# Second attention: every softmax tile turned in blocks by VectorE, with one crossed tile instead of two

## What was changed

All eight tiles of a pair are turned by VectorE in blocks, so the two TensorE turns and the two ScalarE copies of each pair, with their PSUM bank and buffers, are gone. `blocks` and `crossed` hold 8 tiles instead of 6, so a strip is 4 KB a partition instead of 3 KB. `crossed` is held once instead of twice: the crossing of a pair waits until the values product of the pair before is done, where it waited for the one before that. The values product runs over four whole key tiles for either head.

```diff
-        WIDTH = TB + TB // 2
+        WIDTH = 2 * TB
...
-        pT = [sb(f"pT{n}", [P, TB, TB // 2, P]) for n in two]
         blocks = [sb(f"blocks{n}", [P, STRIPS, TB, WIDTH, BLK]) for n in two]
-        crossed = [sb(f"crossed{n}", [P, STRIPS, TB, WIDTH, BLK]) for n in two]
+        crossed = sb("crossed", [P, STRIPS, TB, WIDTH, BLK])
...
             def cross(b, n):
 
                 wait(sp, blocked, b, WIDTH * (n + 1))
-                since(sp, av_done, b, n - 1)
+                since(sp, av_done, b, n)
...
                 wait(pool, blocked, b, WIDTH * (n + 1))
-                since(pool, av_done, b, n - 1)
+                since(pool, av_done, b, n)
...
-            def turn(b, k):
-                wait(pe, p_ready, b, 2 * k + 1)
-                since(pe, pT_ready, b, k // 2)
-                for kt in range(TB):
-                    last = nc.tensor.transpose(p_ps[:, kt * P:(kt + 1) * P],
-                                               tile[(b * NS + k) % RING][0][:, kt * P:(kt + 1) * P], g["ident"][:, :])
-                last.then_inc(pT_ps.sem, 1)
-
...
                 for kt in range(TB):
-                    last = nc.tensor.matmul(o_ps[own(1), :], v[:, kt, (h + 1) * DH:(h + 2) * DH], strips(n, kt)[:, 0:TB, :, :],
-                                            start=(kt == 0), stop=(kt == TB - 1), skip_group_check=True)
-                    odd = kt // 2
-                    for c in (2 * (kt % 2), 2 * (kt % 2) + 1):
-                        part = pT[n % 2][:, c, :, :] if odd else strips(n, c)[:, TB:WIDTH, :, :]
-                        last = nc.tensor.matmul(alternate(o_ps, odd), v[:, c, h * DH:(h + 1) * DH], part,
-                                                start=(c == 0), stop=(c == TB - 1), skip_group_check=True)
+                    for s in two:
+                        h = 2 * n + s
+                        last = nc.tensor.matmul(o_ps[own(s), :], v[:, kt, h * DH:(h + 1) * DH],
+                                                strips(n, kt)[:, s * TB:(s + 1) * TB, :, :],
+                                                start=(kt == 0), stop=(kt == TB - 1), skip_group_check=True)
...
-                for s, at in ((0, TB + i // 2), (1, i)):
-                    if s == 1 or i % 2 == 0:
-                        nc.vector.transpose(blocks[n % 2][:, :, :, at, :].rearrange("p m c j -> p c m j"),
-                                            tile[(b * NS + k) % RING][s][:, :]).then_inc(blocked.sem, 1)
+                for s in two:
+                    nc.vector.transpose(blocks[n % 2][:, :, :, s * TB + i, :].rearrange("p m c j -> p c m j"),
+                                        tile[(b * NS + k) % RING][s][:, :]).then_inc(blocked.sem, 1)
```

More of the change, by code:

```diff
@@ L1088, in attention_b @@
         inv_row = [sb(f"inv_row{n}", [P, S]) for n in two]
-        pT = [sb(f"pT{n}", [P, TB, TB // 2, P]) for n in two]
         blocks = [sb(f"blocks{n}", [P, STRIPS, TB, WIDTH, BLK]) for n in two]
-        crossed = [sb(f"crossed{n}", [P, STRIPS, TB, WIDTH, BLK]) for n in two]
+        crossed = sb("crossed", [P, STRIPS, TB, WIDTH, BLK])
         ctxT = sb("ctxT", [P, PAIRS, S])
         s_ps = [[ps(f"s_ps{m}{s}", S) for s in two] for m in two]
-        p_ps = ps("p_ps", S)
         r_ps = ps("r_ps", S)
@@ L1108, in attention_b @@
         p_ready = Signal(sem("p_ready_b"), 2 * NS)
-        pT_ps, pT_ready = Signal(sem("pT_ps"), NS // 2), Signal(sem("pT_ready"), NS // 2)
         blocked = Signal(sem("blocked"), PAIRS * WIDTH)
@@ L1162, in strip_to @@
         def strip_to(n, a, m):
-            return crossed[n % 2][m * BLK:(m + 1) * BLK, a, :, :, :].rearrange("p c i j -> p (c i j)")
+            return crossed[m * BLK:(m + 1) * BLK, a, :, :, :].rearrange("p c i j -> p (c i j)")
         def strip_from(n, a, m):
             return blocks[n % 2][a * BLK:(a + 1) * BLK, m, :, :, :].rearrange("p c i j -> p (c i j)")
-        def alternate(t, odd):
-            return t[own(0), :].rearrange("p (i o q) -> p i o q", o=2, q=P)[:, :, odd, :]
         def strips(n, kt):
-            return crossed[n % 2][:, :, kt, :, :].rearrange("p a i j -> p i a j")
+            return crossed[:, :, kt, :, :].rearrange("p a i j -> p i a j")
         def x_tiles(b):
@@ L1341, in values @@
                     wait(pe, v_ready, b, n + TB)
-                wait(pe, pT_ready, b, TB // 2 * (n + 1))
                 await_crossing(pe, b, n, 1)
-                h = 2 * n
                 for kt in range(TB):
-                    last = nc.tensor.matmul(o_ps[own(1), :], v[:, kt, (h + 1) * DH:(h + 2) * DH], strips(n, kt)[:, 0:TB, :, :],
-                                            start=(kt == 0), stop=(kt == TB - 1), skip_group_check=True)
-                    odd = kt // 2
-                    for c in (2 * (kt % 2), 2 * (kt % 2) + 1):
-                        part = pT[n % 2][:, c, :, :] if odd else strips(n, c)[:, TB:WIDTH, :, :]
-                        last = nc.tensor.matmul(alternate(o_ps, odd), v[:, c, h * DH:(h + 1) * DH], part,
-                                                start=(c == 0), stop=(c == TB - 1), skip_group_check=True)
+                    for s in two:
[3 more added lines that the diff above has]
+                                                start=(kt == 0), stop=(kt == TB - 1), skip_group_check=True)
                 last.then_inc(av_done.sem, 1)
@@ L1383, in step @@
                 for part in two:
-                    for e, d in at:
-                        if 0 <= d - 1 < ND and part == 1:
-                            turn(e, 2 * (d - 1) + part)
                     for e, d in at:
@@ L1433, in copy_qk @@
                                      scale=(-1.0 / math.sqrt(DH), 1.0)[part]).then_inc(qk_ready.sem, 1)
[L1435 to L1441, removed]
             def exps(b, k, s):
@@ L1462, in step @@
                 for part in two:
-                    for e, d in at:
-                        if 0 <= d - 1 < ND and part == 1:
-                            copy_pT(e, 2 * (d - 1) + part)
                     if part == 0:
@@ L1513, in norm_rows @@
                                             lnb["rstd"][:, i:i + 1], ALU.subtract, ALU.mult).then_inc(ln.ready.sem, 1)
[L1515 to L1521, removed]
             def lowest(b, k, s):
@@ L1525, in lowest @@
                 h, off = 2 * n + s, (TB - 1 - i) * P
-                freed(b, k - RING, s)
+                since(dve, blocked, b, 2 * (k - RING) + s + 1)
                 if s == 0:
```

## The computation

```python
q = (h @ Wq).reshape(B, S, 16, 64); k = (h @ Wk)...; v = (h @ Wv)...
scores = einsum('bqhd,bkhd->bhqk', q, k) / 8 + position_bias   # S = 512
probs = softmax(scores, axis=-1)
ctx = einsum('bhqk,bkhd->bqhd', probs, v).reshape(B, S, 1024)
x = x + ctx @ Wo
```

## The kernel as it stood

| what | value |
|---|---|
| time, median of 3 | 1638.42 us (1637.59 to 1646.71) |
| the profiled execution: time, span | 1650.02 us, 1648.3 us |
| busy over the span: PE, DVE, ACT, POOL | 79%, 58%, 53%, 32% |
| busy between 900 and 1000 us: PE, DVE, ACT | 94.48, 79.20, 60.92 us |
| granted TensorE clock between 900 and 1000 us | 0.98 |
| DMA share between 700 and 1500 us | 0.60, 142 GB/s |
| wait of TensorE for `crossed`, 700 to 1500 us | 5.0 us in all |
| starts of the crossings on GpSimd in one batch | 900.75, 912.85, 927.19, 939.64, 953.87, 966.21, 984.64, 996.76, 1009.47 us |

### Profiler output for the unedited kernel

One profiled execution on the slowest core, in us unless ns is written; L12 is line 12 of the kernel. 1 busy time (PEld: TensorE's weight loads), 2 busy tenths in 40 slices (PEclk: granted clock), 3 DMA queues, 4 the chain that ended last, 5 costly groups with the idle time before them and its releaser, 6 DMA issues. The chain is left out here.

```text
span 1648.3 us, 22492 instructions
## 1 busy us (share of the span) xinstructions
PE 1297.3 (79%) x6676; PEld 636.0 (39%) x6711; DVE 949.3 (58%) x2828; ACT 872.3 (53%) x1716; POOL 521.7 (32%) x789
## 2 busy tenths in 40 slices
PE   1388878878662917999999999899999999996274
PEld 0123323222221702445445454454454544543253
DVE  2435544644231105777978869779778687784211
ACT  0277756765540405665665656656656566562031
POOL 4100222112222441333343343423433344234235
PEclk9699989998985968999999999999999999997687
DMA  3335556434802922565765657646556465565062
GB/s 72 84 73 129 110 114 132 92 75 76 140 18 83 303 27 63 137 158 127 157 161 128 155 127 165 147 107 162 139 131 151 109 155 133 123 141 135 7 156 24
DMA packets 126889, 194.78 MB, mean 118 GB/s; under 512 B 36414, under 2 KB 80909, under 8 KB 126768
## 3 DMA queue, kind: packets, MB, share of 16 engines
q1 hardware_dynamic: 99376, 136.58, 35.0%
q0 software_dynamic: 27392, 56.76, 16.1%
HBM read 61.75 MB, written 36.09 MB: 59 GB/s over the span
## 5 line engine op out<-in xcount | busy, mean ns | idle before, releaser
L1448 ACT ACTIVATE tile<-tile,low 128x512 f32<-128x512 f32 x512 | 364.0, 714 | 275.8 <-DVE low L1530 274.9
L1254 POOL DMA_DIRECT2D crossed<-blocks x512 | 252.2, 501 | 548.3 <-DVE blocks L1543 496.2
L1530 DVE CUSTOM_DVE_ANT_0 tile<-s_ps,bias 128x512 f32<-128x512 f32 x512 | 330.2, 681 | 50.9 <-PE s_ps L1326 39.4
L632 ACT ACTIVATE probs_a<-score_ps,gbound 128x1024 f32<-128x1024 f32 x256 | 268.5, 1113 | 162.2 <-PE score_ps L861 131.0
L1326 PE MATMUL s_ps<-kT,qT 64*128 64x512 f32 x1024 | 274.6, 644 | 37.0 <-DVE low L1530 36.0
L1543 DVE STREAM_TRANSPOSE blocks<-tile 128x512 f32<-128x512 f32 x384 | 256.3, 693 | 0.0
L1346 PE MATMUL o_psb<-crossed,v_b 128*64 128x512 f32 x512 | 243.1, 619 | 15.7 <-DMA crossed<-blocks 15.4
L861 PE MATMUL score_ps<-q_stack,k_stack 128*128 128x512 bf16 x477 | 142.5, 407 | 55.5 <-ACT probs_a L632 27.5
L336 POOL DMA_INDIRECT slots<-rows_r,slot_r x128 | 126.2, 986 | 80.8 <-DVE slot_r L279 40.9
L1326 PEld LDWEIGHTS s_ps<-kT,qT 64*128 64x128 f32 x1024 | 87.2, 190 | 153.4 <-issue 88.4
L875 PE MATMUL o_ps<-probs_a,v_ext 128*32 128x512 f32 x1024 | 144.2, 638 | 0.4 <-ACT probs_a L632 0.4
(11 more groups left out here) (155 smaller groups left out, 1650.0 us busy)
## 6 DMA issues: line engine op xcount, KB each, us to landing
crossed<-blocks SPq DMA_DIRECT2D x512, 96.0 KB
crossed<-blocks POOLq DMA_DIRECT2D x512, 96.0 KB, 3.7
inv_row<-inv_rows SPq DMA_DIRECT2D x128, 128.0 KB, 4.2
k_stack<-k_parts SPq DMA_DIRECT2D x96, 96.0 KB
q_stack<-q_parts SPq DMA_DIRECT2D x96, 96.0 KB
bias_skew<-bias_rows SPq DMA_DIRECT2D x8, 1024.0 KB
w_f<-in_w SPq DMA_DIRECT2D x32, 256.0 KB, 5.3
bias<-bias_skew SPq DMA_DIRECT2D x16, 448.0 KB
```

What stands on the lines that cost most here:

```text
L632: nc.scalar.activation(probs[q % 2][:, c % 4, :], score_ps[c % 2][:, :], ACT.Exp, bias=gbound[:, :]).then_inc(p_ready.sem, 1)
L1254: pool.dma_start(strip_to(n, a, m), strip_from(n, a, m)).then_inc(crossed_sw[n % 2], 16)
L1448: nc.scalar.activation(tile[(b * NS + k) % RING][s][:, :], tile[(b * NS + k) % RING][s][:, :], ACT.Exp, bias=low[n % 2][:, s, i:i + 1], sc ...
L1530: nc.vector.tensor_tensor_reduce(out=tile[(b * NS + k) % RING][s][:, :], in0=s_ps[k % 2][s][:, :], in1=bias[:, h, off:off + S], scale=1.0, ...
```

## On the chip

New time over old: 1.120, so slower.

The kernel after takes 1843.63 us (median of 10, 1833.76 to 1852.2), the kernel before 1646.71 us beside it (median of 10): 197 us more, a ratio of 1.120 with a 95% interval of 1.1166 to 1.1233. The profiled execution has a span of 1846.6 us.

A forecast was written before the change was run, and what follows sets the result against it. The prediction took the closed loop of crossing and values product, 14.5 us a pair, as the bound: 119 us a batch instead of 108.7, 82 us over eight batches, taken as 72, giving 1710 us, between 1668 and 1752.

The forecast's parts named there:

- The mechanism: Attention stage, one crossed tile: crossing waits for the previous pair's product, next product for the crossing; loop of 14.5 us.
- the product, taken as 3.7 us: Values product on TensorE, as a part of the closed loop: 3.7 us of its 14.5 us.
- A loop of 14.5 us: Per pair: product 3.7, release 0.2, issue to first bytes 1.1, transfer 9.3, last landing and semaphore 0.2 us.
- The pair with the output projection: One of a batch's eight pairs: forecast to go from 18.4 to about 17.5 us.
- the crossing, put at 10.8 us: Loop outside the product: release 0.2, issue 1.1, transfer of 2.10 MB at 226 GB/s 9.3, landing and semaphore 0.2 us.
- the 10 us taken off: Whole kernel: 72 us taken as the addition instead of the summed 82, as longer strips may move faster.
- a batch of before that the sum put at 108.7 us: Eight pairs of the stage before the change: 108.7 us, forecast to become 119 us.
- The hope for longer strips: Crossing's DMA: strips may move faster than 226 GB/s; at 250 GB/s loop 13.6 us, addition some 30 us.
- The prediction's sum: Whole kernel: a batch becomes 119 us instead of 108.7; eight batches add 82 us.
- TensorE's transposes and ScalarE's copies: Per pair: eight transposes, 1.2 us, leave TensorE; two copies of 0.6 us leave ScalarE; VectorE gets 1.3 us more.

## Looking back

### Why the prediction was wrong

The prediction forecast 1710 us, in a range of 1668 to 1752, against a measured 1843.63 us.

**The mechanism was right.** It said that with one crossed tile, crossing and values product become a closed loop that sets the pace, whatever TensorE is spared. In the kernel after, the crossing's issue is released by the product (632.1 us of GpSimd's waits), TensorE waits 197.1 us for the crossing where it waited 15.4, and a pair takes 16.9 us instead of 13.8, in the mean of six batches and of four. With the tile held twice and the rest of the change kept (three of 16 bias tables left out, to make room), the kernel took 1700.5 us, 143 us less. With the single hold alone, on the old 3 KB strips, it took 1700 us, 55 more than before.

**The main cause of the outcome is this loop, made long by the strips.** It has two parts in series: 2.10 MB of crossing on DMA engines that are full, and the product. Moving three quarters of each strip, all else as after, gave 1694.9 us, 149 us less; with the tile held twice the same quarter was worth only 42 us. Neither half of the change is dear alone (about 55 us each); together they cost 197, since the longer crossing counts in full only where nothing may overlap it, and since the idle time then has a price of its own.

**The term that failed most is the product, taken as 3.7 us.** This was its length in the trace of before, where TensorE hardly idles. A loop of 14.5 us with work taken off TensorE leaves it an idle gap in nearly every pair, and the prediction did not ask what a gap does to TensorE. The trace of before had one case to learn from: behind a wait of 2.73 us a product took 5.35 us, from 1034.09 to 1039.44, with matmuls of up to 1.06 us where those of the product before it took 0.59:

```profile
1020.07 0.59 PE L1346 MATMUL o_psb<-crossed,v_b 128*64 128x512 f32 x1
...
1034.09 0.61 PE L1346 MATMUL o_psb<-crossed,v_b 128*64 128x512 f32 x1 [2.73 <-DMA crossed<-blocks]
...
1036.16 1.06 PE L1346 MATMUL o_psb<-crossed,v_b 128*64 128x512 f32 x1
```

In the kernel after, behind an idle gap of 3.06 us the granted clock in the product was 0.68, a mixture of the 1.2 and 2.4 GHz levels, and its 16 matmuls took 5.35 us instead of 3.65; behind gaps of 2.64 to 3.56 us it was the same length. Over the run the product is busy 318.4 us, 5.0 us a pair: 1.3 us a pair more than was put in, some 80 us over 64 pairs. It stands in the loop, so the loop passes it on in full. With two matmuls that nobody reads ahead of each product the clock mostly stayed at full and the kernel took 1779 us, 64 us less with more work. The pair with the output projection shows the term alone: it was put at 17.5 us and took 19.2 us from the start of its slow product to that of the next, and 17.5 us where its product was fast, with the tile held twice. The Trainium skill, "TensorE: Matmul & The Clock Gate", section "HAM oscillation — how this bites in real kernels", describes this shape, a short burst of matmuls behind a DMA wait that starts slow every time; this case's trace agrees: between 940 and 1044 us, all six products behind idle gaps of 2.64 to 3.56 us took 5.30 to 5.35 us. Below that it is mixed: the four fast products behind a wait between 788 and 1602 us had waited 1.80 to 2.46 us, and two slow ones 2.14 and 2.22 us.

**A smaller miss was the crossing, put at 10.8 us from the end of one product to the start of the next.** It counted only the strips' 2.10 MB, 9.3 us at the full rate of the engines. The stretch of before that gave this rate says that this is too little: 226 GB/s over 9.2 us are 2.08 MB, for a crossing of 1.57 MB. The rest is other transfers, and the rows of inverse sums (0.26 MB a pair) go through the same full engines after the change too: 2.36 MB at the 239 GB/s that the engines moved in the mean are 9.9 us and not 9.3. Between the products from 940 to 1038 us the gap is 10.5 to 11.7 us, 11.3 in the mean of six; over the 42 pairs of the short kind between 788 and 1602 us it is 11.7 us, 0.9 more than was put in, some 50 us in all. The bytes explain 0.6 of it; the rest wasn't taken apart. In these 42 pairs the product took 4.9 us in the mean, so the loop is 4.9 + 11.7 = 16.6 us, where the prediction had 3.7 + 10.8 = 14.5. Product and gap together are some 130 us over the run, about the whole distance of 134 us between forecast and time. Smaller terms nearly cancel: the 10 us taken off, a time before that is 8 us longer in ten executions (1646.71) than in the three the prediction had, and a batch of before that the sum put at 108.7 us, where the mean of four is 110.3.

**The hope for longer strips was right in kind and small in size.** The prediction's sum gave 82 us on top of the time before, and 10 were taken off because strips of 4 KB might move faster, at up to 250 GB/s. While the engines were full they moved 239 GB/s in the mean, against 231 with the 3 KB strips of before; with three quarters of each strip moved and all else as after it was 229.

**What was right and did not matter:** TensorE's transposes and ScalarE's copies are gone and VectorE has 332.3 us of block transposes instead of 256.3. None of it sets the pace while the loop does.

### What to carry to other kernels

Before a buffer between a transfer and its reader goes from two to one, add up the loop that this closes (release, issue, all bytes that share the engines in that stretch, landing, reader) and compare it with the pace of the stage; a transfer that was fully hidden counts in full from then on. If the reader is TensorE and the loop leaves it idle for microseconds in every turn, price its work at the clock that such a gap leaves, not at that of the busy trace. A gain or a loss inside a loop does not add up as it does outside: the single hold alone cost 55 us, the rest of the change alone 55, and both together 197.

### What the runs showed of the hardware

- The DMA engines, with a share of about 1.0, moved strips between partition groups (with the rows of sums among them) at 229 to 231 GB/s in the mean where the pieces were of 3 KB (before, the single hold alone, three quarters moved), and at 239 to 241 GB/s where they were of 4 KB (after, the tile held twice, TensorE kept busy), over 17 to 34 stretches of 7 us in each.
- The fall of the clock is not a sharp function of the last gap alone: with the idle matmuls a product 2.15 us after them took 5.35 us, and with the tile held twice products after gaps of 2.26 and 2.60 us took 3.65, and one after 2.29 us took 5.35.
- Work that nobody reads made the kernel faster: 1779 us against 1844 us, though TensorE did two more 128x512 float32 matmuls in each of 64 pairs.
